# Building the fp8 copy of a 0/1 matrix on VectorE and counting nonzero words on ScalarE

### What is the reference?

```python
h = jnp.maximum(_layernorm(x, axis=-1), 0.0)     # x: (8192, 128) f32
neigh1 = adj @ h                                  # adj: (8192, 8192) f32, zeros and ones
x1 = jax.nn.swish(neigh1 @ W + b)                 # W: (128, 128)
neigh2 = adj @ x1
return x + jax.nn.swish(neigh2 @ W + b)
```

### Which lines change?

VectorE makes the fp8 copy straight from the f32 chunk, as (word equals 1.0) times 2 (`take` in place of `check`). For a chunk of a direct group it is an instruction of the old check's form, with a sum per partition; for a chunk of a packed group it is a `tensor_scalar` without a sum, and the first fold, which now adds half words (the high half times 1/16), carries the sum. ScalarE makes nothing any more that TensorE reads: it takes the Sign of each word as an integer into a scratch buffer and keeps only the sum, one instruction for a chunk of a direct group, two (even words, odd words) for one of a packed group. It skips row block 0, whose 16 chunks are loaded a second time in stages 6 and 7, four a row block, and counted there. A ring slot is free when both engines have taken it (`vector_took`, `scalar_took`). The sums of both engines are compared at the end. VectorE's row blocks are written out for all stages, without loops.

```diff
+AGAIN = 4
+AGAIN_FROM = NS - CH // (AGAIN * RPS)
+
...
+                def slot_free(q):
+                    sp.wait_ge(vector_took, vector_took_by(stage, r, q - SLOTS + 1))
+                    stand_alone(sp, sync_passed)
+                    sp.wait_ge(scalar_took, loads_before(stage, r) + (q - SLOTS + 1))
+                    stand_alone(sp, sync_passed)
                 for c in range(CH):
+                    q = place(stage, c)
...
                     if not (first and c < SLOTS):
-                        sp.wait_ge(chunk_checked, rb * CH + (c - SLOTS + 1))
-                        stand_alone(sp, sync_passed)
+                        slot_free(q)
                     chunk = 2 * GROUP_ORDER[stage][c // 2] + c % 2
-                    sp.dma_start(ring[:, c % SLOTS, :], adj[rb, chunk]).then_inc(chunk_loaded[c % SLOTS], 16)
+                    sp.dma_start(ring[:, q % SLOTS, :], adj[rb, chunk]).then_inc(chunk_loaded[q % SLOTS], 16)
+                    if stage >= AGAIN_FROM and c % AGAIN == AGAIN - 1:
+                        k = c // AGAIN
+                        q = again_place(k)
+                        slot_free(q)
+                        again = (stage - AGAIN_FROM) * RPS * AGAIN + k
+                        sp.dma_start(ring[:, q % SLOTS, :], adj[0, r * AGAIN + again])\
+                          .then_inc(chunk_loaded[q % SLOTS], 16)
...
-            sp.wait_ge(chunk_checked, RB * CH)
+            sp.wait_ge(vector_took, RB * CH)
+            sp.wait_ge(scalar_took, RB * CH + CH)
...
+            def count_direct(stage, r, q, column):
+                sc.wait_ge(scalar_took, loads_before(stage, r) + (q - 1))
+                stand_alone(sc, scalar_passed)
+                sc.wait_ge(chunk_loaded[q % SLOTS], slot_loads(stage, r, q))
+                stand_alone(sc, scalar_passed)
+                nc.scalar.activation(signs[q % 2], ring[:, q % SLOTS, :].bitcast(u32), ACT.Sign,
+                                     accum_out=filled_direct[:, bass.ds(column, 1)]).then_inc(scalar_took, 1)
+            def count_filled(stage, r, q, column):
+                sc.wait_ge(scalar_took, loads_before(stage, r) + (q - 1))
+                stand_alone(sc, scalar_passed)
+                sc.wait_ge(chunk_loaded[q % SLOTS], slot_loads(stage, r, q))
+                stand_alone(sc, scalar_passed)
+                words = ring[:, q % SLOTS, :].bitcast(u32).rearrange("p (n two) -> p n two", two=2)
+                counts = filled.rearrange("p g k -> p (g k)")
+                for parity in range(2):
+                    to = signs[q % 2][:, parity * CHUNK // 2:(parity + 1) * CHUNK // 2]
+                    last = nc.scalar.activation(to, words[:, :, parity], ACT.Sign,
+                                                accum_out=counts[:, bass.ds(column + parity, 1)])
+                last.then_inc(scalar_took, 1)
...
+                if stage == 0 and not first:
+                    sc.wait_ge(h_ready, LN_PIECES)
...
                     for half in range(2):
-                        c = 2 * p + half
-                        if half == 0 and not (first and p < F8_SLOTS):
-
-                            sc.wait_ge(groups_done, rb * GR + (p - F8_SLOTS + 1))
-                        sc.wait_ge(chunk_loaded[c % SLOTS], rb * (16 * CH // SLOTS) + 16 * (c // SLOTS + 1))
-                        stand_alone(sc, scalar_passed)
-                        nc.scalar.activation(f8ring[:, p % F8_SLOTS, half * CHUNK:(half + 1) * CHUNK],
-                                             ring[:, c % SLOTS, :], ACT.Copy, scale=ONE8,
-                                             saturate=False).then_inc(f8_made, 1)
+                        q = place(stage, 2 * p + half)
+                        if first:
+                            continue
+                        if not is_direct(stage, p):
+                            count_filled(stage, r, q, packed_index(stage, r, p) * 4 + 2 * half)
+                            continue
+                        count_direct(stage, r, q, direct_index(stage, r, p) + half)
+                    if stage >= AGAIN_FROM and p % 2:
+                        again = (stage - AGAIN_FROM) * RPS * AGAIN + p // 2
+                        count_filled(stage, r, again_place(p // 2), (r * AGAIN + again) * 2)
...
+            sc.sem_inc(scalar_took, CH)
             stages(sc, row_block, alone=(0, 1, DIRECT_LAST))
             copy_neigh(NS, 0, RB)
+            sc.wait_ge(scalar_took, RB * CH + CH)
...
-            def check(rb, c):
-                ve.wait_ge(f8_made, rb * CH + (c + 1))
-                word = ring[:, c % SLOTS, :]
-                nc.vector.scalar_tensor_tensor(out=word, in0=word, scalar=1.0, in1=word,
-                                               op0=ALU.is_equal, op1=ALU.not_equal,
-                                               accum_out=strays[:, bass.ds(rb * CH + c, 1)])\
-                  .then_inc(chunk_checked, 1)
+            def take(stage, r, p, half):
+                first = stage == 0 and at_start(r)
+                rb = r + RPS * stage
+                q = place(stage, 2 * p + half)
+                word = ring[:, q % SLOTS, :]
+                if half == 0 and not (first and p < F8_SLOTS):
+                    ve.wait_ge(groups_done, rb * GR + (p - F8_SLOTS + 1))
+                ve.wait_ge(chunk_loaded[q % SLOTS], slot_loads(stage, r, q))
+                stand_alone(ve, vector_passed)
+                to = f8ring[:, p % F8_SLOTS, half * CHUNK:(half + 1) * CHUNK]
+                if is_direct(stage, p):
+                    nc.vector.scalar_tensor_tensor(out=to, in0=word, scalar=1.0,
+                                                   in1=code.broadcast_to([P, CHUNK]),
+                                                   op0=ALU.is_equal, op1=ALU.mult, saturate=False,
+                                                   accum_out=ones_direct[:, bass.ds(direct_index(stage, r, p) + half, 1)])\
+                      .then_inc(vector_took, 1)
+                else:
+                    nc.vector.tensor_scalar(to, word, 1.0, ONE8, ALU.is_equal, ALU.mult,
+                                            saturate=False).then_inc(vector_took, 1)
...
-                src = f8ring[:, p % F8_SLOTS, :].bitcast(u32)
-                fold(folded[:, :], src[:, 4 * WORDS:], src[:, :4 * WORDS], ALU.logical_shift_right, 4)
+                ve.wait_ge(vector_took, r * CH + (RPS * stage * CH + 2 * p + 2))
+                src = f8ring[:, p % F8_SLOTS, :].bitcast(u16)
+                nc.vector.scalar_tensor_tensor(out=folded[:, :].bitcast(u16), in0=src[:, 8 * WORDS:],
+                                               scalar=1.0 / 16, in1=src[:, :8 * WORDS],
+                                               op0=ALU.mult, op1=ALU.add,
+                                               accum_out=ones_sum[:, bass.ds(packed_index(stage, r, p), 1)])\
+                  .then_inc(pack_steps, 1)
...
                 for p in range(GR):
-                    check(rb, 2 * p)
+                    take(stage, r, p, 0)
                     if p and not is_direct(stage, p - 1):
                         pack_2(stage, r, p - 1)
-                    check(rb, 2 * p + 1)
+                    take(stage, r, p, 1)
...
-            stages(ve, row_block)
+            stages(ve, row_block, alone=range(NS))
...
-            ve.wait_ge(chunk_checked, RB * CH)
+            ve.wait_ge(vector_took, RB * CH)
+            ve.wait_ge(scalar_took, RB * CH + CH)
             step(1, nc.vector.tensor_scalar(found[:, 0:1], tops[:, :], LIMIT, None, ALU.is_gt))
-            step(2, nc.vector.tensor_scalar(strays[:, :], strays[:, :], 1.0, None, ALU.mult, ALU.add,
-                                            accum_out=found[:, 1:2]))
-            step(3, nc.vector.tensor_tensor(found[:, 2:3], found[:, 0:1], found[:, 1:2], ALU.add))
+            step(2, nc.vector.scalar_tensor_tensor(out=ones_direct[:, :], in0=ones_direct[:, :],
+                                                   scalar=1.0 / ONE8, in1=filled_direct[:, :], op0=ALU.mult,
+                                                   op1=ALU.not_equal, accum_out=found[:, 1:2]))
+            for half in range(2):
+                nc.vector.scalar_tensor_tensor(out=filled[:, :, 2 * half], in0=filled[:, :, 2 * half + 1],
+                                               scalar=256.0, in1=filled[:, :, 2 * half],
+                                               op0=ALU.mult, op1=ALU.add).then_inc(counts_made, 1)
+            ve.wait_ge(counts_made, 2)
+            step(3, nc.vector.scalar_tensor_tensor(out=filled[:, :, 1], in0=filled[:, :, 0], scalar=16.0,
+                                                   in1=filled[:, :, 2], op0=ALU.mult, op1=ALU.add))
+            step(4, nc.vector.scalar_tensor_tensor(out=ones_sum[:, :], in0=ones_sum[:, :], scalar=0.25,
+                                                   in1=filled[:, :, 1], op0=ALU.mult, op1=ALU.not_equal,
```

(48 more changed lines are left out.)

### What did one profiled run look like?

The page is one execution under the profiler, slowest core; times in us unless marked ns, Lnnn a source line. Parts: engine busy times, 40 slices in busy tenths (PEclk is TensorE's granted clock), DMA queues, the critical chain, the costliest instruction groups (busy, mean ns, idle before and its releaser), DMA issues.

```text
span 1040.9 us, 13996 instructions
## 1 busy us (share of the span) xinstructions
PE 940.4 (90%) x4354; PEld 433.4 (42%) x4354; DVE 827.3 (79%) x1300; ACT 566.1 (54%) x414; POOL 96.0 (9%) x44
## 2 busy tenths in 40 slices
PE   2567587889998989999999999999999999999996
PEld 0223232334444444444444444444444444445553
DVE  6999999999999999998989797839667394235443
ACT  6987666576667665766656565636365361000000
POOL 1322010101010110101010102002020020100000
PEclk9789999889999999999999999999999999999999
DMA  8678999998889998897969697948849295000011
GB/s 365 245 282 332 365 344 351 343 349 341 354 335 360 357 337 331 344 361 285 370 264 368 267 366 262 354 171 321 324 174 363 109 361 203 1 21 31 31 40 42
DMA packets 40221, 281.71 MB, mean 271 GB/s; under 512 B 4465, under 2 KB 4721, under 8 KB 6769
## 3 DMA queue, kind: packets, MB, share of 16 engines
q1 hardware_dynamic: 40176, 281.17, 70.8%
HBM read 276.96 MB, written 4.19 MB: 270 GB/s over the span
## 4 chain that ended last, share of the span: by engine, by line
PE 61%; DVE 14%; DMA 13%; issue 6%; ACT 6%; DVEq 0%; SPq 0%; ACTq 0%
PE bank_first L777 23%; PE bank_sum L770 21%; PE bank_sum L785 15%; DMA adj_ring<-adj_dram 12%; DVE adj_ring L544 8%; ACT f_ring L388 5%; PE bank_z L762 2%; DVE folded L550 1%; DVE folded_twice L550 1%; DVE packed L550 1%; DVE unpacked L516 1%; PE bank_first L762 1%; DMA acc<-x_dram 0%; DVE unpacked L586 0%; ACT acc L337 0%
## 5 line engine op out<-in xcount | busy, mean ns | idle before, releaser
L544 DVE SCALAR_TENSOR_TENSOR adj_ring<-adj_ring 128x2048 f32<-128x2048 f32 x256 | 588.0, 2310 | 94.8 <-ACT f_ring L388 93.8
L777 PE MATMUL bank_first<-f_ring,h_parts 128*128 128x512 fp8e4 x2048 | 537.2, 390 | 92.5 <-POOL h_parts L453 41.7
L388 ACT ACTIVATE f_ring<-adj_ring 128x2048 fp8e4<-128x2048 f32 x256 | 485.0, 1908 | 221.3 <-DMA adj_ring<-adj_dram 199.9
L777 PEld LDWEIGHTS bank_first<-f_ring,h_parts 128*128 128x128 f16 x2048 | 201.6, 100 | 355.6 <-issue 140.7
L785 PE MATMUL bank_sum<-f_ring,x_parts 128*128 128x512 fp8e4 x896 | 258.3, 380 | 0.0
L770 PE MATMUL bank_sum<-unpacked,x_parts 128*128 128x512 fp8e4 x1152 | 256.5, 379 | 0.0
L770 PEld LDWEIGHTS bank_sum<-unpacked,x_parts 128*128 128x128 f16 x1152 | 112.6, 98 | 132.7
L785 PEld LDWEIGHTS bank_sum<-f_ring,x_parts 128*128 128x128 f16 x896 | 87.9, 98 | 106.4 <-issue 1.1
L586 DVE TENSOR_SCALAR unpacked<-packed 128x128 uint32 (+3 forms) x368 | 72.4, 270 | 53.4 <-PE bank_sum L770 53.2
L460 POOL TENSOR_SCALAR neigh<-neigh 128x512 f32<-128x512 f32 x16 | 43.7, 2733 | 750.5 <-ACT x_parts L360 750.5
L413 ACT ACTIVATE f_ring<-f_ring 128x512 f32<-128x512 f32 x16 | 10.1, 630 | 122.0 <-DVE f_ring L603 122.0
(11 more groups left out here) (40 smaller groups left out, 159.4 us busy)
## 6 DMA issues: line engine op xcount, KB each, us to landing
adj_ring<-adj_dram SPq DMA_DIRECT2D x256, 1024.0 KB, 5.3
acc<-x_dram SPq DMA_DIRECT2D x4, 1024.0 KB, 9.8
adj_ring<-x_dram SPq DMA_DIRECT2D x1, 4096.0 KB, 13.0
out_dram<-adj_ring SPq DMA_DIRECT2D x16, 256.0 KB, 2.0
w_sb<-w_dram SPq DMA_DIRECT2D x1, 64.0 KB, 18.3
b_sb<-b_dram SPq DMA_DIRECT2D x1, 64.0 KB, 20.0
```

Of the source, the lines that this page charges most:

```text
L388: nc.scalar.activation(f8ring[:, p % F8_SLOTS, half * CHUNK:(half + 1) * CHUNK], ring[:, c % SLOTS, :], ACT.Copy, scale=ONE8, saturate=Fal ...
L544: nc.vector.scalar_tensor_tensor(out=word, in0=word, scalar=1.0, in1=word, op0=ALU.is_equal, op1=ALU.not_equal, accum_out=strays[:, bass.d ...
L777: last = nc.tensor.matmul(bank_first[:, :], part[:, g * GT + t, :], f8_tile(p % F8_SLOTS, t), start=p == 0 and t == 0 and part is h_hi, st ...
```

### How long did it take before?

| | before |
|---|---|
| median of 3 runs | 1040.14 us (1039.45 to 1041.08) |
| profiled execution | 1042.67 us |
| its span, first to last instruction | 1040.9 us |
| PE busy | 940.4 us (90%) |
| DVE busy | 827.3 us (79%) |
| ACT busy | 566.1 us (54%) |
| DMA, mean over the span | 271 GB/s |

### What did the forecast say?

VectorE was taken to bound the kernel before 422.2 us, DMA next. Row block 7 would end at 389.1, 33.1 us earlier; 1042.7 - 33.1 - 2.5 = 1007 us, range 984 to 1063.

### Faster or slower?

Change in run time: -3.2%.

The changed kernel takes 1007.59 us (median of 4 runs, 1005.82 to 1008.34), 0.968 of the kernel before (95% interval 0.966 to 0.970). The forecast was 1007, with 984 to 1063 as its range. The profiled execution ran 1008.34 us with a span of 1006.6.

A forecast was written before the change was run, and what follows sets the result against it.

The forecast's parts named there:

- The bound: Before 422.2 us: VectorE sets the pace, busy 48.9 of 49.3 us in row block 1, with DMA close behind.
- The terms: Instruction costs per chunk: take 1.14 us, first fold 1.38, Sign with read 1.16, packed chunk 2.32 on ScalarE.
- Row block 0: First row block, 80.2 us before the change: forecast to end at 66.5 us, bounds 61 and 69.
- Row blocks 1 to 3: The three after the first: 45.2 us each, DMA at 388 GB/s setting the pace; bounds 42.5 and 48.1.
- hand-over: About 2 us a row block beyond VectorE's counted work before the change, kept as an addition to each later row block.
- row block 4: With row block 5, 12 groups' matmuls: 41.4 us plus 0.9 for z, so 45.5 us forecast.
- the sum: End of row block 7, from 66.5 + 3 x 45.2 + 2 x 45.5 + 2 x 48: 389.1 us in place of 422.2.
- The memory rival: DMA stays at 347 GB/s, row blocks at 48.9 us, only the first row block gains: time 1026; chance 0.11.
- The counting rival: ScalarE's Signs of every second word are slow, 3.5 us a packed chunk, and bound row blocks 1 to 7: 1074; chance 0.12.
- The take rival: VectorE's take at one word a cycle, 2.13 us: row blocks about 50 to 52, time 1063; chance 0.09.
- Cover: Behind row block 7, TensorE's work hides additions: 20 chunks a row block, 54 us of DMA, under 63 in stages 6 and 7.

### Why the forecast came out, and where its steps did not

1. *The bound.* "VectorE sets the pace and DMA is close behind it": shown from both sides. Takes as slow as the checks bring VectorE's pace back (1084), half a check in the kernel before gives about two thirds of the gain (1017), and without any counts the time stays (1007.4), with DMA's share at 1.00 in row blocks 1 to 3.
2. *The terms.* Take 1.14 forecast and 1.14 measured; Sign with read 1.16 and 1.11; packed chunk 2.32 and 2.2. The first fold was put too high, at 1.38 with 0.15 for its wait on the take ahead, and measured 1.15: the third fold lies in between and hides the wait.
3. *Row block 0* was the step that missed: 66.5 (61 to 69) forecast, 72.2 measured. The idle time was about right, 6.4 us for 6.1; VectorE's busy time was not, 65.8 for 60.4. I kept the stretches of the kernel before as they were, six folds and 11.6 us. With the change all eight subtractions of GpSimd stretch something, takes too, 15.1 us: 3.5 of the 5.4 us. The window also holds the first two takes of row block 1.
4. *Row blocks 1 to 3* were forecast at 45.2 each (43.2 for DMA and 2 for hand-over) and took 43.1, 43.4 and 41.4: DMA ran at 398 to 403 GB/s with hardly a gap, so no hand-over shows. That is 7.7 us less, and it made up for row block 0 (5.7 more) and row block 4 (47.5 for 45.5). So it is by luck that the sum, 389.1 for 388.4, is closer than its terms: two errors of opposite sign. The hand-over had no row of its own (VectorE was idle only 0.4 of 49.3 us in row block 1 of the kernel before), and the upper bound of 48.1 left it out, where the lower one of 42.5 has it.
5. *The memory rival.* It would have kept 48.9 us a row block. The figure of some 358 GB/s from HBM to a core in the Trainium skill's page "SBUF — State Buffer", section "A bandwidth-pool intuition that's wrong (but worth ruling out)", does not hold for this one core alone: 398 to 416 GB/s over 40 to 85 us, so the measurement decides.
6. *The counting rival.* Its mechanism is real (3.0 us a packed chunk gives 1032), but every second word costs only 7%. Of the two rules of the Trainium skill, that of "SBUF — State Buffer", under "Door 1" (two hits in a 16-byte line suffice), comes close for this ScalarE read; the one for VectorE's ports in "Vector Engine (DVE) Microarchitecture Reference", section 5.2, does not carry over to it.
7. *The take rival* did not come true, and its price of 1063 was too low: 1084. Row block 7 ended at 456.5, not 445, of which row block 0 is 5.8 us (87.8 for 82, with its stretches), and stage 4, which the sum left to TensorE, took 8 us more.
8. *Cover.* The second loading costs nothing (1007.0), and TensorE is busy 466.6 of the 467.4 us behind 388.4.

### What carries over to other kernels?

Cut the span where the bound changes, and work out which engine or queue is next in line before counting a gain: here VectorE at 2.8 us a chunk gave way to DMA at 2.6, and ScalarE at 2.2, with its other work, is only just below it. Work that crowds a starved start can be cheaper when it is repeated later under another bound: 16.8 MB loaded again under TensorE's work cost nothing, counting them at the start cost 11 us. Look at what an otherwise idle engine does to the one that sets the pace: eight subtractions were better done by the busy engine itself.

### What was not expected of the hardware?

Which instruction of VectorE is stretched beside GpSimd differs between the kernels. In row block 0 of the kernel before it was six folds (2.2 to 2.6 us), and none of the 16 checks, which kept 2.28 to 2.32 us. In the changed kernel it is four folds (2.34 to 3.14 us), a 16-element instruction (1.80 for 0.18), two takes (3.13 for 1.22) and a pair of takes that together last 1.9 us longer. Among these forms the order of the starts accounts for it. VectorE in the kernel before, then GpSimd beside it:

```profile
45.55 2.29 DVE L544 SCALAR_TENSOR_TENSOR adj_ring<-adj_ring 128x2048 f32<-128x2048 f32 x1
47.76 0.08 DVE L544 DVE_READ_ACCUMULATOR adj_ring<-adj_ring 128x1 f32 x1
47.76 2.34 DVE L550 SCALAR_TENSOR_TENSOR folded_twice<-folded 128x256 uint32<-128x256 uint32 x1
```

```profile
46.41 3.40 POOL L453 TENSOR_TENSOR h_parts<-acc,h_parts 128x1024 f16<-128x1024 f32 x1 [5.64 <-ACT h_parts L342]
```

The check, already running when the subtraction starts, keeps its length; the subtraction lasts 3.40 us, where it lasts 2.13 at other times; and the fold that starts under it ends 0.3 us behind it. In thirteen of the fourteen cases the instruction that was running is spared and one that starts under the subtraction is stretched; the pair of takes is one line and does not show which of the two it is. A check that starts late is stretched too: 3.23 us from 341.95, beside a GpSimd instruction from 340.83 to 343.03. The first two subtractions of the kernel before stretched nothing: one ran almost wholly while VectorE stood idle, the other beside the statistics of the layer norm. ScalarE's accumulator read takes 0.19 us but adds only 0.09 us from start to start.
